# The marking of picks one beat earlier, in front of the next scores, in a routed attention and expert kernel

## The chip, the cores and the metric

The kernel runs on one core of one Trainium2 chip. The metric is the device time of one execution in microseconds. Engines are named as the profile names them: PE is TensorE, DVE is VectorE, ACT is ScalarE, POOL is GpSimd, SP is SyncE.

## The reference

The input is 8 images of 128 channels and 32x32 pixels; each pixel is a token of 128 channels, 8192 tokens in all. After a group norm and a deformable convolution come two blocks on the tokens, and the change lies in the dispatch of the second one, which runs inside the stage of the first one:

```python
t = t + _L1_attn_ref(_ln_t(t), ...)   # 8 heads, window of 65 keys; layer norm, relu(x W_lin), layer norm
t = t + _L1_ffn_ref(_ln_t(t), ...)
# inside the latter, over all 8192 tokens:
logits = xt @ Wr + br                        # 8 experts
probs = softmax(logits); top_p, top_idx = top_k(probs, 2)
weights = top_p / top_p.sum(axis=-1)
# each token goes to its two experts: normalised row -> W1 -> gelu -> W2, summed by weight
```

## The kernel before

The stages follow each other: a front (norm and offsets), the sampling of the convolution, `middle` (attention, its two layer norms, and the dispatch), the experts, and the sum of each token's two rows. Only `middle` is touched.

`middle` splits the tokens into 16 halves of 512 (h = 0 to 15), each of 4 units of 128, and runs a loop over beats t that is written out for each engine apart. Every engine issues its share of beat t in a fixed order, and semaphores join them. In beat t

- PE (order in the loop at L1598) makes the scores of unit t+1 (L1467), turns the output of unit t-2 (L1507), makes the first product of the beat (L1414), turns the powers of unit t (L1480), does the `layers` of the beat (a wait for DVE's L1836 of unit t+1 first; then, depending on t mod 4, L1517, L1521, L1525, L1531, L1537, L1541, L1545), the other products (L1414, L1417, L1421), and the mix of unit t-1 (L1498);
- DVE (loop at L2010) takes the scores of unit t+1 out of PSUM with bias (`soft`: L1836, then the maximum L1842), and does copies of the beat (L1849, L1816, L1822, L1827, L1886, L1891) and the scaling of the mix (L1857, L1859). At the end of the beat stand the steps of the dispatch;
- ACT takes the exponentials of unit t+1 (L1652) in two halves around its `layers` work (L1681, L1685, L1691, L1698, L1705, L1706, L1710, L1714), then roots (L1721, L1725, L1729);
- POOL (loop at L1364) multiplies for the norms (L1370 `xs`, L1377 `z`, L1381 `XA`, L1386), makes the rows to be sent (`rows`: L1340, L1342, two per tile) and sends them with indirect DMAs (L1359).

The beat t belongs to a kind by t mod 4: `xs` of a half falls in a beat with t mod 4 = 0, the choice in t mod 4 = 1.

The dispatch works on groups of halves: `PARTS` holds five groups of two halves (8 tiles of 128 tokens) and then six groups of one half (4 tiles). Five steps of a group are put into beats by `beat_of`: CHOOSE (logits, the 8 sorted values per token, L1918 to L1933), ORDER (`mark`: indices of the maxima L1939, their cast L1942, the two one-hot tables L1946 and their sum L1949), COUNT (PE's sums over tokens, the copy L1954, and POOL's `rows`), PLACE (positions, L1963 to L1999), and WRITE (the sends). For the groups whose last half is below 12, choice falls in beat 21 for the first group, then 29, 37, 45 and 53 for the other pairs, 57 and 60 for the single halves 10 and 11. In `mark` DVE reads only what `choose` wrote. On POOL `rows` of beat t is written behind `z` and `XA` of that beat and ahead of `xs` of the next.

Of the kernel before, what the change touches and what calls it, by code (L numbers as in the profile page):

```python
# [1002 lines left out]
def middle(nc, d, X, XA, const, aw, lay, mid, ew, table, slots, done):  # L1003
# [51 lines left out]
    def turn_beat(h):  # L1055
        return 7 + US * h + (8 if h <= 10 else 7 if h == 11 else 6 if h == 12 else 5)
# [7 lines left out]
    def beat_of(g, what):  # L1064

        last = PARTS[g][-1]
        steps = (0, 1, 2, 3, 4) if last < 12 else (0, 1, 2, 2, 3) if last == 12 else (0, 0, 1, 1, 2)
        return turn_beat(last) + 2 + steps[what]

    def group_at(t, what):  # L1070
        found = [g for g in range(GRP) if beat_of(g, what) == t]
        return found[0] if found else None
# [1371 lines left out]
```

How the kernel before makes its waits and increments, by code:

```python
            @block.scalar  # L145
            def _(act):
                act.wait_ge(cleared, 4)
                act.activation(ahead[:], eps[:], ACT.Sqrt)
                act.wait_ge(avg, 2)
                act.activation(sd[:], p_stat[:, 8:16], ACT.Sqrt, bias=eps[:]).then_inc(rooted, 1)
                act.wait_ge(w_in, 16 * 8)
                act.wait_ge(stat, 5)
                def image(n, j):
                    if not isinstance(n, int) or n >= 2:
                        act.wait_ge(tap_done, n * TD - TD)
                        act.wait_ge(dw_done, n * 2 - 2)
                    act.activation(xnp[j][:, 1:1 + SIDE, 1:1 + SIDE],
                                   X[:, bass.ds(n * PIX, PIX)].rearrange("p (a b) -> p a b", a=SIDE),
                                   ACT.Identity, bias=nb[:, bass.ds(n, 1)],
                                   scale=rs[:, bass.ds(n, 1)]).then_inc(normed, 1)
                    for h in range(2):
                        act.wait_ge(val_done, n * 2 + h + 1)
                        act.activation(
                            VP[:, bass.ds(n, 1), 2 + h * HALF:2 + (h + 1) * HALF, 2:2 + SIDE]
                            .rearrange("p o a b -> p (o a) b"),
                            p_val[h][:].rearrange("p (a b) -> p a b", a=HALF),
                            ACT.Identity, bias=vpb[:]).then_inc(val_out, 1)
# [3 lines left out]
            @block.vector  # L174
            def _(dve):
                dve.wait_ge(w_in, 16 * 8)
                for k in range(PT):
```

## Time and profile before

| | |
|---|---|
| median of 3 runs | 1398.97 us (1395.86 to 1401.28) |
| profiled execution | 1397.11 us, its span 1395.3 us |
| mean granted TensorE clock | 0.92 |
| `middle`, first to last L1836 | 559.9 to 983.8 us, 64 of them |
| busy in the span | PE 83%, DVE 70%, ACT 54%, POOL 52% |

The span is the time from the first to the last instruction. The granted clock is that of TensorE as a part of 2.4 GHz. A beat is read here from one L1836 to the next, since each beat has one: the stretch from L1836 of unit t+1 to that of unit t+2 is called the stretch of beat t.

### The profile page before, as it was taken

The numbers are of one execution on the slowest core, as the hardware profiler recorded it, in microseconds if no ns is written. First come the engines' busy times: TensorE is split into PE (matmuls) and PEld (weight loads), VectorE is DVE, ScalarE is ACT, GpSimd is POOL, SyncE is SP. The second block draws the span as 40 slices with busy tenths as digits, with TensorE's granted clock in tenths as the row PEclk, the third lists the DMA queues.
The fourth block names the chain that finished last, engine by engine and source line by source line (L and its number), as shares of the span: only waits on it lengthen the run. The fifth ranks groups of instructions, "written<-read, shape, count | busy, mean of one in ns | idle before, by whom it ended". The sixth has DMA issues, their size and how long they took to land. (4 is left out here: it accounts for less than half of the span.)

```text
span 1395.3 us, 41344 instructions
## 1 busy us (share of the span) xinstructions
PE 1154.0 (83%) x13398; PEld 775.1 (56%) x13399; DVE 973.0 (70%) x2338; ACT 756.6 (54%) x1970; POOL 719.4 (52%) x844
## 2 busy tenths in 40 slices
PE   3983498989999898899978879887672999999965
PEld 1552144444444444566656556555452999999953
DVE  4996889899898864567777777788664444444425
ACT  1221545455555533578867767676441777777740
POOL 3000287778778784012156645566663555655540
PEclk9997599999999999899999999999755999999985
DMA  3000000000000002221111212112212222222228
GB/s 132 0 0 25 25 1 1 0 0 0 0 0 0 0 1 86 64 47 30 43 46 45 52 32 69 49 48 54 97 38 57 62 67 67 67 68 66 69 85 317
DMA packets 67555, 66.63 MB, mean 48 GB/s; under 512 B 13135, under 2 KB 57167, under 8 KB 67175
## 3 DMA queue, kind: packets, MB, share of 16 engines
q1 hardware_dynamic: 56679, 43.14, 11.4%
q0 software_dynamic: 8448, 17.58, 3.9%
q10 hardware_dynamic: 2304, 4.20, 0.8%
q8 instruction: 85, 1.39, 0.4%
q14 instruction: 39, 0.32, 0.1%
HBM read 29.93 MB, written 23.00 MB: 38 GB/s over the span
## 5 line engine op out<-in xcount | busy, mean ns | idle before, releaser
L2221 ACT ACTIVATE e_hT<-e_ph,e_b 128x128 f32<-128x128 f32 x544 | 155.0, 368 | 77.3 <-PE e_ph L2178 77.3
L1652 ACT ACTIVATE a_E<-a_E,a_nm 128x96 f32<-128x96 f32 x512 | 148.8, 364 | 88.6 <-DVE a_nm L1842 87.0
L474 POOL TENSOR_TENSOR s_pc<-s_wide,VP 128x512 f32<-128x512 f32 x112 | 143.1, 1278 | 61.4 <-ACT s_wide L553 55.4
L707 PE MATMUL s_pbc<-s_AT,s_sel 120*128 120x512 bf16 x400 | 134.7, 387 | 31.7 <-ACT s_wide L553 17.0
L465 POOL TENSOR_TENSOR s_acc<-s_acc,s_pb 128x512 f32<-128x512 f32 x112 | 142.3, 1270 | 22.0 <-DVE s_pb L636 21.5
L2189 PE MATMUL e_py<-e_shared,e_hT 128*128 x1088 | 151.3, 282 | 1.4 <-ACT e_hT L2221 0.8
L718 PE MATMUL s_pout<-s_pa,s_opT 128*128 128x512 f32 x288 | 151.7, 608 | 0.0
L2178 PE MATMUL e_ph<-e_xT,e_w1s 128*128 128x128 f32 x1088 | 148.4, 280 | 0.3 <-DVE e_w1s L2250 0.2
L1359 POOL DMA_INDIRECT slots<-m_pay,m_pos x128 | 126.1, 985 | 41.7 <-issue 40.7
L2159 POOL DMA_INDIRECT picks<-e_yw,e_rows x136 | 135.0, 993 | 22.6 <-POOL e_tick L2157 21.0
L2178 PEld LDWEIGHTS e_ph<-e_xT,e_w1s 128*128 128x128 f32 x1088 | 134.5, 195 | 2.5 <-issue 1.4
L2189 PEld LDWEIGHTS e_py<-e_shared,e_hT 128*128 128x128 f32 x1088 | 132.7, 192 | 5.1 <-issue 3.3
L553 ACT ACTIVATE s_wide<-s_pbc 128x512 f32<-128x512 f32 x112 | 66.4, 593 | 115.7 <-PE s_pbc L707 115.7
L636 DVE TENSOR_TENSOR s_pb<-s_pbc,VP 128x512 f32<-128x512 f32 x144 | 98.3, 683 | 27.8 <-PE s_pbc L707 27.8
L723 PE MATMUL s_pout<-s_pc,s_opT 128*128 128x512 f32 x224 | 114.7, 593 | 0.0
L707 PEld LDWEIGHTS s_pbc<-s_AT,s_sel 120*128 120x128 bf16 x400 | 38.3, 98 | 131.2 <-issue 55.8
L636 DVE TENSOR_TENSOR s_pa<-s_pbc,VP 128x512 f32<-128x512 f32 x144 | 98.5, 684 | 12.3 <-PE s_pbc L707 11.8
L2250 DVE COPY e_w1s<-e_w 128x512 f32 x136 | 59.7, 439 | 67.9 <-issue 67.9
L2256 DVE TENSOR_TENSOR e_yb<-e_py,e_b 128x128 f32<-128x128 f32 x136 | 39.7, 292 | 76.9 <-PE e_py L2189 76.6
L1467 PE MATMUL a_ps<-e_shared,a_Q 32*32 32x96 f32 x4096 | 66.7, 255 | 21.5 <-issue 5.8
L1836 DVE SCALAR_TENSOR_TENSOR a_E<-a_ps,a_bias 128x768 f32<-128x768 f32 x64 | 61.1, 955 | 29.3 <-PE a_ps L1467 29.1
L2157 POOL TENSOR_TENSOR e_tick<-e_tick 1x1 f32<-1x1 f32 x136 | 24.9, 183 | 100.3 <-ACT e_yw L2214 100.2
(271 smaller groups left out, 2408.9 us busy)
## 6 DMA issues: line engine op xcount, KB each, us to landing
a_V<-a_VT SPq DMA_DIRECT2D x176, 68.0 KB, 2.5
e_rows<-slots SPq DMA_DIRECT2D x136, 66.0 KB, 1.8
c_y<-picks SPq DMA_DIRECT2D x16, 512.0 KB, 6.0
X<-in_x SPq DMA_DIRECT2D x8, 512.0 KB, 8.3
out<-c_o ACTq DMA_DIRECT2D x16, 256.0 KB, 5.1
picks<-e_yw,e_rows POOLq DMA_INDIRECT x136, 2.3
e_w<-in_w SPq DMA_DIRECT2D x1, 2048.0 KB, 8.0
slots<-m_pay,m_pos POOLq DMA_INDIRECT x128
```

The lines of the kernel that those rows point to most:

```text
L465: nc.gpsimd.tensor_tensor(acc[j][:], before, prod_b[b % 3][:], ALU.add)\
L474: nc.gpsimd.tensor_tensor(prod_c[k][:].rearrange("p (a b) -> p a b", a=HALF), wide[k][:].rearrange("p (a b) -> p a b", a=HALF), window(n, ...
L636: dve.tensor_tensor(out[:].rearrange("p (a b) -> p a b", a=HALF), p_bc[bank_of["spread", t]][:].rearrange("p (a b) -> p a b", a=HALF), win ...
L707: pe.matmul(p_bc[bank_of["spread", t]][:], sel[:, t % 5, :], AT[j][:, t // 5, :], start=True, stop=True).then_inc(bc, 1)
L718: pe.matmul(p_out[j][:], opT[:], prod_a[a % 3][:], start=(a == 0), stop=False)\
L723: pe.matmul(p_out[j][:], opT[:], prod_c[(j * NC + i) % 2][:], start=False, stop=False)\
L1359: nc.gpsimd.indirect_dma_start(out=slots, out_offset=bass.IndirectOffsetOnAxis(ap=pos[:, c, a + k:a + k + 1].bitcast(U32), axis=0), in_=pa ...
L1652: act.activation(E[t % 2][:, o, :], E[t % 2][:, o, :], ACT.Exp, bias=nm[:, t % 2, o:o + 1]).then_inc(powered, 1)
L2159: nc.gpsimd.indirect_dma_start(out=picks, out_offset=bass.IndirectOffsetOnAxis(ap=rows[j][:, P:P + 1].bitcast(U32), axis=0), in_=yw[j][:], ...
L2178: last = pe.matmul(p_h[j % 2][:, q * P:(q + 1) * P], w1s[j % 2][:, q, :], xT[j % 2][:], start=True, stop=True)
L2189: last = pe.matmul(p_y[j % 2][:, 0:P], hT[j % 2][:, q, :], w2[:, bass.ds(e, 1), q * P:(q + 1) * P].rearrange("p o h -> p (o h)"), start=(q ...
L2221: ins = act.activation(hT[j % 2][:, q, :], p_h[j % 2][:, q * P:(q + 1) * P], ACT.Gelu, bias=b1[:, bass.ds(e, 1), q:q + 1].rearrange("p o h ...
```

## The change

In `beat_of` the step ORDER of groups whose last half is below 12 gets the beat of CHOOSE; COUNT, PLACE and WRITE stay in their beats. In DVE's loop `mark(g)` stands behind `choose(g)`, so it is now issued directly behind it. It concerns seven groups: five of 8 tiles, two of 4.

```diff
     def beat_of(g, what):
 
         last = PARTS[g][-1]
-        steps = (0, 1, 2, 3, 4) if last < 12 else (0, 1, 2, 2, 3) if last == 12 else (0, 0, 1, 1, 2)
+        steps = (0, 0, 2, 3, 4) if last < 12 else (0, 1, 2, 2, 3) if last == 12 else (0, 0, 1, 1, 2)
         return turn_beat(last) + 2 + steps[what]
```

DVE before, from the end of the choice in beat 21 (the first pair) to L1836 of unit 24. Names of tiles: `m_` is the dispatch, `a_` the attention, `l_` its layers.

```order
L1930 MAX m_top<-m_LT 128x8 x8
L1933 TENSOR_TENSOR m_dif<-m_top 128x8
L1836 SCALAR_TENSOR_TENSOR a_E<-a_ps,a_bias 128x768
L1842 TENSOR_REDUCE a_nm<-a_E 128x8
L1816 TENSOR_SCALAR e_shared<-a_pm,a_bk 128x512
L1849 COPY a_PT<-a_pt 96x512
L1827 SCALAR_TENSOR_TENSOR XA<-a_pm,l_boc,XA 128x512
L1857 RECIPROCAL a_rsum<-a_po 128x8
L1859 TENSOR_TENSOR a_O<-a_po,a_rsum 128x128
L1939 MAX_INDEX m_idx<-m_top,m_LT 128x8 x8
L1942 CAST m_fidx<-m_idx 128x16
L1946 TENSOR_TENSOR m_hot<-m_num,m_fidx 128x64 x2
```

DVE now, from the same place.

```order
L1930 MAX m_top<-m_LT 128x8 x8
L1933 TENSOR_TENSOR m_dif<-m_top 128x8
L1939 MAX_INDEX m_idx<-m_top,m_LT 128x8 x8
L1942 CAST m_fidx<-m_idx 128x16
L1946 TENSOR_TENSOR m_hot<-m_num,m_fidx 128x64 x2
L1949 TENSOR_TENSOR m_both<-m_hot 128x64
L1836 SCALAR_TENSOR_TENSOR a_E<-a_ps,a_bias 128x768
L1842 TENSOR_REDUCE a_nm<-a_E 128x8
L1816 TENSOR_SCALAR e_shared<-a_pm,a_bk 128x512
L1849 COPY a_PT<-a_pt 96x512
```

The four lines of `mark` went from behind L1859 of one beat to ahead of L1836 of the same beat; behind L1859 stands now the next L1836. The four other pairs and the two single halves move alike.

On POOL nothing moved. These are its rows around the multiplications that the beats 30 and 32 of the second pair need, before and now; the pair L1340, L1342 stands there 8 times and is shown at its begin and end.

```order
L1377 TENSOR_TENSOR l_z<-l_c2g,l_sq 128x512
L1381 TENSOR_TENSOR XA<-XA,n_nsq 128x512
L1340 TENSOR_SCALAR m_pay<-m_pay,m_inv,m_nb 128x128
L1342 TENSOR_SCALAR m_pay<-m_pay,m_inv,m_nb 128x128
...
L1340 TENSOR_SCALAR m_pay<-m_pay,m_inv,m_nb 128x128
L1342 TENSOR_SCALAR m_pay<-m_pay,m_inv,m_nb 128x128
L1370 TENSOR_TENSOR l_xs<-XA,l_sq 128x512
```

The order of PE, ACT and SP is the same before and now too.

## Rows read from the trace of the kernel before

**Rows 1.** Page, part 1: busy time of each engine.

```profile
PE 1154.0 (83%) x13398; PEld 775.1 (56%) x13399; DVE 973.0 (70%) x2338; ACT 756.6 (54%) x1970; POOL 719.4 (52%) x844
```

**Rows 2.** Windows, second pair: beats 29 to 32; length, busy by engine, clock.

```profile
core 0: us, PE busy (x) PEld busy (x) DVE busy (x) ACT busy (x) POOL busy (x), PEclk, DMA share, GB/s
745.77:751.78 6.01, 5.63 (x151) 4.09 (x150) 4.85 (x18) 4.99 (x14) 2.08 (x3) 1.00 0.17 50
751.78:761.17 9.39, 6.85 (x153) 4.29 (x151) 8.25 (x28) 5.71 (x16) 2.95 (x4) 1.00 0.36 83
761.17:767.71 6.54, 5.54 (x143) 4.73 (x144) 4.16 (x10) 4.37 (x13) 6.54 (x16) 0.74 0.00 0
767.71:777.68 9.97, 8.08 (x156) 4.80 (x156) 8.26 (x34) 5.93 (x17) 3.05 (x4) 1.00 0.01 3
```

**Rows 3.** Timeline, DVE, beat 30: start, duration, in brackets the wait before.

```profile
751.78 0.95 DVE L1836 SCALAR_TENSOR_TENSOR a_E<-a_ps,a_bias 128x768 f32<-128x768 f32 x1
...
757.08 0.08 DVE L1939 MATCH_VALUE_LOAD m_idx<-m_top,m_LT 128x8 f32 x1
...
758.29 1.23 DVE L1942 CAST m_fidx<-m_idx 128x16 f32<-128x16 uint32 x1
759.55 1.39 DVE L1946 TENSOR_TENSOR m_hot<-m_num,m_fidx 128x64 f32<-128x64 f32 x2
```

**Rows 4.** Timeline, POOL, beats 30 to 32, second pair.

```profile
758.22 1.26 POOL L1377 TENSOR_TENSOR l_z<-l_c2g,l_sq 128x512 f32<-128x512 f32 x1 [9.77 <-ACT l_sq L1725]
759.45 1.25 POOL L1381 TENSOR_TENSOR XA<-XA,n_nsq 128x512 f32<-128x512 f32 x1
...
767.60 0.44 POOL L1342 TENSOR_SCALAR m_pay<-m_pay,m_inv,m_nb 128x128 f32<-128x128 f32 x1
768.01 1.27 POOL L1370 TENSOR_TENSOR l_xs<-XA,l_sq 128x512 f32<-128x512 f32 x1
```

**Rows 5.** Timeline, DVE, fifth pair, beat 54, where POOL has no L1381.

```profile
931.70 0.08 DVE L1939 MATCH_VALUE_LOAD m_idx<-m_top,m_LT 128x8 f32 x1
...
932.91 0.86 DVE L1942 CAST m_fidx<-m_idx 128x16 f32<-128x16 uint32 x1
933.80 0.48 DVE L1946 TENSOR_TENSOR m_hot<-m_num,m_fidx 128x64 f32<-128x64 f32 x2
```

**Rows 6.** Line L1942 over the run: ns min/median/max, starts, forms.

```profile
L1942 DVE CAST m_fidx<-m_idx x11: 171/216/1255, 699.1 to 1042.9; 128x8 f32<-128x8 uint32 x6, 128x16 f32<-128x16 uint32 x5
```

**Rows 7.** Timeline, PE, second pair: beats 31 and 32.

```profile
762.17 1.13 PE L1521 MATMUL a_ps<-l_sq,k_ones 128*128 128x512 f32 x2 [3.54 <-DVE a_E L1836]
763.13 1.92 PE L1531 MATMUL a_ps<-m_both_w,X 128*128 128x136 f32 x8
...
770.36 1.02 PE L1525 MATMUL a_ps<-l_xs,l_ling 128*128 128x512 f32 x2
```

**Rows 8.** Timeline, POOL `xs` of the first and the fifth pair.

```profile
709.55 1.27 POOL L1370 TENSOR_TENSOR l_xs<-XA,l_sq 128x512 f32<-128x512 f32 x1 [0.78 <-ACT l_sq L1721]
...
941.20 1.27 POOL L1370 TENSOR_TENSOR l_xs<-XA,l_sq 128x512 f32<-128x512 f32 x1
```

**Rows 9.** Timeline, PE L1525 of the first and the fifth pair.

```profile
712.17 1.02 PE L1525 MATMUL a_ps<-l_xs,l_ling 128*128 128x512 f32 x2
...
942.62 1.10 PE L1525 MATMUL a_ps<-l_xs,l_ling 128*128 128x512 f32 x2 [0.45 <-POOL l_xs L1370]
```

**Rows 10.** Windows, the stretches of the count: first pair, fifth pair.

```profile
701.90:709.51 7.61, 6.62 (x143) 5.20 (x144) 4.16 (x9) 4.52 (x13) 6.87 (x16) 0.56 0.01 2
...
934.46:940.21 5.75, 4.10 (x143) 3.32 (x144) 3.95 (x9) 3.78 (x12) 5.75 (x13) 1.00 0.07 16
```

**Rows 11.** Timeline, PE, fifth pair, ahead of the count.

```profile
935.46 1.13 PE L1521 MATMUL a_ps<-l_sq,k_ones 128*128 128x512 f32 x2 [2.19 <-DVE a_E L1836]
936.42 1.09 PE L1531 MATMUL a_ps<-m_both_w,X 128*128 128x136 f32 x8
```

**Rows 12.** Timeline, PE scores of unit 60 (marking of half 10), DVE's L1836 behind.

```profile
960.19 0.95 PE L1467 MATMUL a_ps<-e_shared,a_Q 32*32 32x96 f32 x64 [0.46 <-ACT l_sq L1710]
...
961.55 0.95 DVE L1836 SCALAR_TENSOR_TENSOR a_E<-a_ps,a_bias 128x768 f32<-128x768 f32 x1
```

## Prediction

> **What bounds the kernel now.** The page's busy times come first: PE is the busiest engine, 83% of the span, and DVE 70% [rows 1], but those shares mix stages, and the edit touches only the steps of seven groups in `middle`. So I cut the stage into the stretches between two L1836, since every beat waits for that instruction, and put the windows of the stretches side by side. In the second pair the reader is to see four stretches of 6.01, 9.39, 6.54 and 9.97 us [rows 2]: choice, marking, count, placing. In the marking and placing stretches DVE is busy 8.25 and 8.26 us; it is DVE's work behind L1836, in one line with the next L1836, that makes them long. In the choice stretch it is busy 4.85 us of 6.01 and the L1836 that ends it begins with no wait in brackets [rows 3]: the scores were there already. The timelines of one beat then show who waits for whom.
>
> **Why the marking is long now.** From the first L1939 at 757.08 to the next L1836 at 761.17 the marking takes 4.09 us [rows 2, 3]. The cast takes 1.23 us and the two one-hot operations 1.39, while in another group the same kind of cast takes 171 ns [rows 6]. The reason is beside it on POOL: L1377 runs from 758.22 to 759.48, L1381 from 759.45 to 760.70 [rows 4]. The cast ends at 759.52 with L1377, and the one-hot tables end when L1381 has ended. In the fifth pair POOL has only the first of the two; there the cast takes 0.86 us and the tables 0.48 [rows 5]. The Trainium skill (SBUF — State Buffer, Who interferes with whom) calls the port pair of VectorE and GpSimd an exclusive lock, where whoever starts second blocks for the whole instruction; by that rule, the trace agrees.
>
> **The change, part 1: the marking itself.** In the choice beat POOL is quiet: between the last send and L1377 it idles 9.77 us in the second pair [rows 4]. So there the marking should take what it takes without POOL. From the fifth pair: 1.21 us from 931.70 to the cast, 0.20 for a cast free of POOL (0.17 for the small form, a little more for twice the columns) [rows 6], and 0.66 from the tables to the L1836 with which the next stretch begins, at 934.46 [rows 5, 10]. Together 2.07 us; bounds are this and 4.09, should POOL not be the reason. The choice stretch becomes 6.01 + 2.07 = 8.1 us, since the L1836 behind it had its scores and nothing covers the 2.07. The marking stretch loses 4.09 of DVE, to 5.3 us; the scores then decide it, and I take 5.4. The first half of the sum alone would be 13.5 us against 15.4, a gain of 1.9.
>
> **Part 2: the count stretch.** PE now idles 3.54 us before L1521 because L1836 is late by the marking, and then runs L1531's 8 matmuls in 1.92 us [rows 7] where the fifth pair, after an idle of 2.19 us, has 1.09 [rows 11]. The granted clock of the stretch is 0.74 of 2.4 GHz (0.56 in the first pair), so part of it ran at 1.2 GHz, against 1.00 in the fifth [rows 2, 10]. With the marking in the choice beat PE idles about 1.6 us there, less than 2.19, and should stay at full clock; the count stretch goes from 6.54 towards the 5.75 of the fifth pair [rows 10], I take 6.0 since its writes into X now meet L1381. Up to here DVE and PE would be 2.4 us ahead of before in the second pair.
>
> **Part 3: where it is given back.** The moved L1836 is also the start of a chain that does not get shorter: L1836, ACT's exponentials, L1710, L1725, then on POOL L1377, L1381, sixteen rows of the dispatch, and `xs`. L1377 starts 758.22 - 751.78 = 6.44 us behind L1836 and waits for L1725 alone; from there POOL works without a gap until `xs` ends at 769.28 [rows 3, 4]. All of it is work in POOL's order, and none of it was waiting for the marking. So it moves by the full 2.07 us, to 771.35. PE's L1525 of beat 32 needs `xs`; it begins now at 770.36, right behind its neighbour, with `xs` there for 1.08 us [rows 4, 7]. In the fifth pair, where L1525 waits for it, it begins 0.15 us behind the end of `xs` [rows 8, 9]. With that lag L1525 of the second pair begins at 771.5, 1.1 us later than before, however early DVE and PE are. The same sum for the others: the first pair's `xs` had waited 0.78 us for ACT, so it ends 2.07 - 0.78 later, at 712.1, and L1525 moves from 712.17 to 712.3, 0.1; the third and fourth, worked out in the same way, come to 0.9 and 1.0; in the fifth nothing is free and it is the full 2.1 [rows 8, 9]. Together 5.2 us later for the five pairs.
>
> What is queued behind L1525 on PE is the product for L1816 and the mix, and DVE's whole placing (the 9.97 stretch) waits for them, so this lateness reaches the next L1836 in full. What PE and DVE gained in parts 1 and 2 becomes idle time ahead of L1525: L1836 of the placing beat would come at 745.77 + 19.5 = 765.3, PE is ready for L1525 2.65 us behind it as it is now (770.36 - 767.71), at 767.9, and idles until 771.5, 3.6 us [rows 2, 7].
>
> **Part 4: the clock.** The 3.54 us of idle ahead of L1521 in the second pair are followed by a lower clock; 3.6 us ahead of L1525 should be too. From the start of L1521 to the end of L1531 the second pair takes 2.88 us and the fifth 2.05 [rows 7, 11]: 0.8 us more. The first pair, with its clock of 0.56, bounds the price from above: its count stretch is 7.61 - 5.75 = 1.86 us longer than the fifth's [rows 10]. The lower bound for a pair is nothing, if the clock stays up. I take 1.3, between 0.8 and 1.86, for each of four pairs, and 0.5 for the fifth, whose idle is shorter because no L1517 stands there: 5.7 us. The clock price of the old place is no saving, because the path no longer runs through it. The Trainium skill (TensorE: Matmul & The Clock Gate, HAM oscillation) says that a PE that waits between bursts is throttled again and pays at every burst; by that rule the sum has these 5.7 us, by the fifth pair's row, where 2.19 us of idle cost nothing, it has none of them.
>
> **Part 5: the single halves 10 and 11.** Their marking has 4 tiles and is free of POOL's multiplications, so it costs about the same 1.15 us in both places (half of 1.21, 0.17, and some 0.35). Before, it lay at the end of a stretch whose scores ended at 961.14, 0.4 us ahead of L1836, and these scores wait for ACT's L1710 [rows 12], which hangs on the L1836 before and moves with it. So little of the 1.15 comes back: 0.7 us lost for half 10, 0.3 for half 11. I take 1.0.
>
> **Sum.** 5.2 + 5.7 + 1.0 = 11.9 us, on the profiled execution 1397.1 + 11.9 = 1409.0 us, on the median 1398.97 + 11.9 = 1410.9. The two starting points differ by 1.9; I say 1410. The tail of the stage waits for DVE's placing of the last groups, so the lateness is carried to the experts and not absorbed.
>
> **Rivals.**
> - *The clock stays up.* Then part 4 is nothing, and the change costs 5.2 + 1.0 = 6.2 us: 1405. For it: idles of 2.19 us cost nothing [rows 11]. Against: 3.54 us did cost, and the idle here is as long as that.
> - *Faster: `xs` does not decide.* If POOL's rows end in time for L1525, the pairs keep the gain of parts 1 and 2: 6.01 + 9.39 + 6.54 = 21.94 becomes 8.1 + 5.4 + 6.0 = 19.5, 2.4 us for each of four pairs, 0.5 for the fifth, less 1.0 for the halves: 9 us, 1389. The point from which this decides is `xs` ending before about 767.8 in the second pair, 3.6 us earlier than I work out. For it speaks only that the old path ran through the marking; against it stands the margin of 1.08 us between `xs` and L1525.
> - *The marking stays long.* If the cast and the tables are slow for a reason that goes with them, each pair costs 4.09 in place of 2.07, 2 us more along the POOL chain: 11.9 + 10 = 22, 1420. Against: the fifth pair and the 171 ns cast.
> - *Nothing is to be seen.* The moved work lands in slack that I overlook and the two sides cancel: 1399.
>
> **How the numbers follow.** The forecast (slower by 12) 0.48, clock stays up 0.21, marking stays long 0.08, nothing 0.11, faster 0.12. The likeliest one's own range is 1407 to 1414 (clock price of 0.8 to 1.86 in four pairs, and the starting point). The range for 8 in 10 goes from 1400 to 1417: it leaves out the faster case and most of the long marking. Half a per cent, 7 us, is about what a measurement of this kernel can tell from no change. Slower by more than that: nearly all of the forecast, the long marking, and a small part of the clock case, 0.60; within it, 0.27; faster, 0.13.
>
> **What would show it.** In the changed profile: L1942 of the pairs at about 0.2 us and the marking near 2.1; stretches of about 8.1, 5.4 and 6.0 us; PE's longest idle moved from ahead of L1521 to ahead of L1525, ended by POOL's `xs`, some 3.6 us in four pairs; a clock below 1 in the placing stretch and 1.00 in the count stretch. I am wrong if L1525 of the pairs shows no wait, or if L1377 starts less than 6 us behind the moved L1836.

## The result, and the profile of the changed kernel

The changed kernel takes 1414.66 us, the median of 4 runs (1412.21 to 1415.98), against 1399.01 us of the kernel before in 4 runs (1395.86 to 1401.28): ratio 1.0111, interval 1.0087 to 1.0136. It is slower. Its profiled execution took 1415.98 us, span 1414.2 us, where the one before had 1397.11 and 1395.3. It was measured again later, on two chips (below), with ratios of 1.0075 and 1.0085.

The busy times of the engines, from part 1 of the page after, answer to [rows 1]. PE is busy 7 us longer in a span that is 19 us longer, and the others no longer than before. So the time is waiting, and some PE work at a lower clock.

```profile
PE 1161.3 (82%) x13398; PEld 773.9 (55%) x13399; DVE 971.0 (69%) x2338; ACT 756.5 (53%) x1970; POOL 719.2 (51%) x844
```

The windows of the changed kernel come next. Each row is the stretch from one L1836 to the next: choice, marking, count, placing and the one behind it, of the first pair and then of the second, and last the placing of the fifth pair. The columns are those of [rows 2].

```profile
core 0: us, PE busy (x) PEld busy (x) DVE busy (x) ACT busy (x) POOL busy (x), PEclk, DMA share, GB/s
687.04:695.04 8.00, 7.26 (x160) 5.09 (x158) 6.70 (x39) 5.18 (x14) 0.00 (x0) 1.00 0.12 28
695.04:700.68 5.64, 4.63 (x135) 2.65 (x136) 4.40 (x8) 3.67 (x11) 0.00 (x0) 1.00 0.48 111
700.68:706.95 6.27, 5.17 (x152) 4.16 (x153) 5.14 (x9) 5.92 (x17) 5.41 (x8) 1.00 0.03 7
706.95:721.63 14.68, 10.01 (x156) 5.22 (x156) 8.26 (x33) 6.28 (x17) 6.69 (x14) 0.88 0.00 1
721.63:729.41 7.78, 6.74 (x142) 4.53 (x143) 3.68 (x7) 3.96 (x11) 4.20 (x6) 0.78 0.17 46
749.37:757.08 7.71, 6.85 (x159) 4.89 (x157) 6.71 (x39) 5.07 (x14) 1.22 (x2) 1.00 0.20 53
757.08:762.56 5.48, 4.47 (x135) 2.56 (x136) 4.41 (x8) 3.51 (x11) 0.00 (x0) 1.00 0.46 107
762.56:769.22 6.66, 5.41 (x152) 4.22 (x153) 5.14 (x8) 6.22 (x17) 5.70 (x9) 1.00 0.01 3
769.22:782.01 12.79, 8.42 (x156) 4.59 (x155) 8.26 (x34) 6.06 (x17) 6.75 (x13) 1.00 0.01 3
...
950.00:962.04 12.04, 7.86 (x152) 4.54 (x152) 9.27 (x38) 6.01 (x18) 4.83 (x10) 0.86 0.01 3
```

In the second pair 6.01, 9.39, 6.54 and 9.97 us became 7.71, 5.48, 6.66 and 12.79 [rows 2]. The first three stretches together are shorter, 19.85 against 21.94, and the placing stretch takes that back and more, with as much DVE work as before (8.26 us). The count stretches now have a clock of 1.00, where 0.74 and 0.56 stood [rows 2, 10]; the 0.88 of the first pair's placing stretch is new.

Why the marking got short is seen on DVE, end of the choice beat of the second pair (start, duration):

```profile
755.13 0.08 DVE L1939 MATCH_VALUE_LOAD m_idx<-m_top,m_LT 128x8 f32 x1
...
756.34 0.17 DVE L1942 CAST m_fidx<-m_idx 128x16 f32<-128x16 uint32 x1
756.55 0.36 DVE L1946 TENSOR_TENSOR m_hot<-m_num,m_fidx 128x64 f32<-128x64 f32 x2
...
757.08 0.95 DVE L1836 SCALAR_TENSOR_TENSOR a_E<-a_ps,a_bias 128x768 f32<-128x768 f32 x1
```

Cast 0.17 us and tables 0.36, where [rows 3] have 1.23 and 1.39. The line L1942 over the whole run now has no long case left (ns minimum, median, maximum), which answers to [rows 6]:

```profile
L1942 DVE CAST m_fidx<-m_idx x11: 171/174/286, 694.3 to 1060.2; 128x8 f32<-128x8 uint32 x6, 128x16 f32<-128x16 uint32 x5
```

Where it went is seen on POOL and PE in the same pair. First POOL, which answers to [rows 4]; the sixteen rows of the dispatch lie without a gap where the dots stand.

```profile
763.52 1.26 POOL L1377 TENSOR_TENSOR l_z<-l_c2g,l_sq 128x512 f32<-128x512 f32 x1 [12.63 <-ACT l_sq L1725]
764.75 1.26 POOL L1381 TENSOR_TENSOR XA<-XA,n_nsq 128x512 f32<-128x512 f32 x1
...
773.28 1.25 POOL L1370 TENSOR_TENSOR l_xs<-XA,l_sq 128x512 f32<-128x512 f32 x1
```

Then PE, which answers to [rows 7]; in brackets the idle time before and what ended it.

```profile
758.09 1.13 PE L1541 MATMUL a_ps<-l_sq,k_ones 128*128 128x512 f32 x2 [1.24 <-DVE a_E L1836]
...
764.78 1.10 PE L1521 MATMUL a_ps<-l_sq,k_ones 128*128 128x512 f32 x2 [1.11 <-ACT l_sq L1674]
765.71 1.09 PE L1531 MATMUL a_ps<-m_both_w,X 128*128 128x136 f32 x8
...
774.59 1.13 PE L1525 MATMUL a_ps<-l_xs,l_ling 128*128 128x512 f32 x2 [2.61 <-POOL l_xs L1370]
```

L1377 starts 763.52 - 757.08 = 6.44 us behind the moved L1836, as before, and `xs` 16.20 us behind it, before 16.23. So POOL's chain has shifted as a whole in this pair. The wait of 3.54 us ahead of L1521 is down to 1.11, and a wait of 2.61 us stands ahead of L1525, ended by `xs`. In the five pairs it is 2.79, 2.61, 2.78, 2.69 and 2.59 us. The first and the fifth pair, again PE's timeline, show it with the longer products of a lower clock (2.08 and 1.74 us, where the second pair has 1.13); they answer to [rows 9].

```profile
712.55 2.08 PE L1525 MATMUL a_ps<-l_xs,l_ling 128*128 128x512 f32 x2 [2.79 <-POOL l_xs L1370]
...
954.54 1.74 PE L1525 MATMUL a_ps<-l_xs,l_ling 128*128 128x512 f32 x2 [2.59 <-POOL l_xs L1370]
```

**The balance.** From L1836 of unit 22 (the first choice) to that of unit 63 the kernel took 297.4 us before and 311.4 now. Split by stretches, the sum over the five pairs:

| us | choice + marking + count | placing | all stretches outside the pairs |
|---|---|---|---|
| before | 109.2 | 48.8 | 139.4 |
| changed | 99.0 | 68.2 | 144.2 |

The change gains 10.2 us in front and loses 19.4 in the placing stretches. The rest of the span's growth (18.9 - 14.0 = 4.9 us) lies ahead of unit 22 and behind unit 63; the spans of three profiles of the changed kernel, 1414.2, 1406.8 and 1414.6, differ by more than that.

### The profile page after: what moved, and what is told of

Same layout as the page of the kernel before. It is cut to its first block and busy times, and to the rows that moved or that the text cites. A ratio compares the mean times of both kernels' runs of the same rounds, so it can differ in the third digit from the quotient of the medians.

```text
span 1414.2 us, 41344 instructions
## 1 busy us (share of the span) xinstructions
PE 1161.3 (82%) x13398; PEld 773.9 (55%) x13399; DVE 971.0 (69%) x2338; ACT 756.5 (53%) x1970; POOL 719.2 (51%) x844
## 3 DMA queue, kind: packets, MB, share of 16 engines
q8 instruction: 85, 1.39, 0.4%
## 5 line engine op out<-in xcount | busy, mean ns | idle before, releaser
L474 POOL TENSOR_TENSOR s_pc<-s_wide,VP 128x512 f32<-128x512 f32 x112 | 143.1, 1277 | 61.2 <-ACT s_wide L553 55.1
L636 DVE TENSOR_TENSOR s_pa<-s_pbc,VP 128x512 f32<-128x512 f32 x144 | 98.4, 683 | 12.3 <-PE s_pbc L707 11.8
L1836 DVE SCALAR_TENSOR_TENSOR a_E<-a_ps,a_bias 128x768 f32<-128x768 f32 x64 | 61.1, 955 | 33.1 <-PE a_ps L1467 31.7
L1377 POOL TENSOR_TENSOR l_z<-l_c2g,l_sq 128x512 f32<-128x512 f32 x13 | 16.5, 1268 | 122.9 <-ACT l_sq L1725 122.9
```

What stands on the lines that cost most here:

```text
L474: nc.gpsimd.tensor_tensor(prod_c[k][:].rearrange("p (a b) -> p a b", a=HALF), wide[k][:].rearrange("p (a b) -> p a b", a=HALF), window(n, ...
L636: dve.tensor_tensor(out[:].rearrange("p (a b) -> p a b", a=HALF), p_bc[bank_of["spread", t]][:].rearrange("p (a b) -> p a b", a=HALF), win ...
```

## The experiments

Twelve measurements follow, of ten kernels: the changed one was measured twice more and the fastest one twice. Each stands beside the kernel before on the same chip, which took 1402.89 us there for e1 to e4, 1401.29 for e5 to e8 and 1401.77 for e9 to e12. Where an expectation names a time, it counts from 1399 us, so its ratio is the better comparison. Where a kernel has lines added ahead of an instruction, that instruction's line number is 3 higher: L1528 is then L1525, L1839 is L1836, L1984 is L1981. The table splits each profile as above.

| kernel | ratio to before, interval | front three | placing | outside |
|---|---|---|---|---|
| before | | 109.2 | 48.8 | 139.4 |
| changed | 1.0111 (1.0087 to 1.0136) | 99.0 | 68.2 | 144.2 |
| changed, again (e5) | 1.0075 (1.0047 to 1.0102) | 98.7 | 66.0 | 142.8 |
| changed, third (e12) | 1.0085 (1.0059 to 1.0112) | 99.1 | 67.7 | 145.9 |
| only the pairs moved (e6) | 1.0047 (1.0029 to 1.0064) | 99.4 | 67.4 | 143.0 |
| changed, PE filled (e3) | 1.0033 (1.0015 to 1.0051) | 99.4 | 62.7 | 147.3 |
| changed, rows late (e1) | 1.0018 (1.0004 to 1.0031) | 99.5 | 56.6 | 150.7 |
| changed, rows early (e7) | 0.9956 (0.9936 to 0.9975) | 100.1 | 48.4 | 145.2 |
| before, rows late (e2) | 1.0077 (1.0058 to 1.0096) | 110.7 | 56.8 | 145.5 |
| before, rows early (e9) | 1.0002 (0.9982 to 1.0021) | 108.0 | 48.5 | 143.1 |
| marking early in its beat (e4) | 0.9963 (0.9942 to 0.9983) | 90.2 | 66.5 | 138.8 |
| the same, PE filled (e10) | 0.9964 (0.9945 to 0.9983) | 89.9 | 62.5 | 143.6 |
| marking early, rows early (e8) | 0.9881 (0.9856 to 0.9906) | 92.5 | 48.5 | 144.8 |
| the same again (e11) | 0.9881 (0.9856 to 0.9907) | 92.7 | 48.4 | 141.2 |

The last column moves by several us between profiles of one kernel, so it is no evidence for an edit by itself. Part of it goes with the clock. In the two profiles of the fastest kernel (e8, then e11), the four stretches behind the first pair's placing take 29.91 us at a mean clock of 0.83 and 26.13 us at 1.00:

```profile
716.43:746.34 29.91, 26.84 (x577) 17.68 (x578) 17.88 (x43) 19.51 (x54) 18.50 (x19) 0.83 0.23 60
716.20:742.33 26.13, 22.59 (x577) 15.01 (x578) 17.93 (x43) 19.25 (x54) 18.54 (x19) 1.00 0.26 69
```

### Take POOL's rows away from `xs`: one beat later

The theory was that the sixteen rows ahead of `xs` turn the gain into a wait. The rival was that the marking's new place costs by itself. Two kernels put the rows of the pairs directly behind `xs`, one with the change and one without:

```diff
                         nc.gpsimd.tensor_tensor(xs[:], tokens(h), sq1[:], ALU.mult).then_inc(scaled1, 1)
+                    g = group_at(t - 1, COUNT)
+                    if g is not None and len(PARTS[g]) > 1:
+                        rows(g)
...
                     g = group_at(t, COUNT)
-                    if g is not None:
+                    if g is not None and len(PARTS[g]) == 1:
                         rows(g)
```

> The change, and POOL's sixteen rows of each pair issued one beat later, directly behind the multiplication xs instead of ahead of it. Theory (the lateness comes through POOL: L1836 moved by the marking, then L1725, L1377, L1381, sixteen rows, xs, L1525): xs ends some 7 us earlier, L1525 no longer waits for it, the clock stays at 1.00 in the placing stretch, stretches of about 8.0, 5.5, 6.4 and 10.0 us, and the gain of the marking without POOL is kept: 1389 to 1397 us, below the kernel before. Rival (the longer choice stretch, or the marking itself, makes the kernel slower, POOL only follows): the time stays at 1410 to 1416.

> The kernel before with the same later place of POOL's rows, marking where it was. Theory: before the change xs was ready about 1 us ahead of L1525 in four pairs and waited for in the fifth alone, so moving the rows gives next to nothing: 1396 to 1399 us. Rival (the later rows help by themselves, so that e1 proves nothing on the change): 1385 to 1393.

Measured: 1404.51 us against 1402.89, and 1413.81. Both missed: neither lies at or below the kernel before. The wait was removed as the theory said. In the first of them, timelines of POOL and PE in the second pair, `xs` waits for ACT alone and L1528 for nothing:

```profile
768.51 1.27 POOL L1370 TENSOR_TENSOR l_xs<-XA,l_sq 128x512 f32<-128x512 f32 x1 [3.56 <-ACT l_sq L1724]
...
771.17 1.02 PE L1528 MATMUL a_ps<-l_xs,l_ling 128*128 128x512 f32 x2
```

But its placing stretches take 11.7 to 11.8 us in four pairs, not 9.97. The DVE and POOL timelines beside each other, still the first kernel and the second pair, show what is new in them:

```profile
776.39 1.42 DVE L1980 TENSOR_TENSOR m_base_row<-m_total,m_region 128x8 f32<-128x8 f32 x1
...
776.32 0.47 POOL L1342 TENSOR_SCALAR m_pay<-m_pay,m_inv,m_nb 128x128 f32<-128x128 f32 x1
776.75 1.03 POOL L1389 TENSOR_TENSOR n_nsq<-XA 128x512 f32<-128x512 f32 x1
```

The kernel with late rows and the old marking has the same on the next such operation:

```profile
782.44 1.35 DVE L1984 TENSOR_TENSOR m_total<-m_total,m_scan 128x8 f32<-128x8 f32 x1
...
782.73 1.03 POOL L1389 TENSOR_TENSOR n_nsq<-XA 128x512 f32<-128x512 f32 x1
```

In the kernel before this operation takes 0.16 us:

```profile
775.28 0.16 DVE L1981 TENSOR_TENSOR m_total<-m_total,m_scan 128x8 f32<-128x8 f32 x1
```

An addition of 8 columns takes 1.35 to 1.42 us in place of 0.16, and ends when POOL's multiplication ends (777.81 and 777.78; 783.79 and 783.76). The scans beside POOL's rows take 0.29 to 0.31 us in the second kernel in place of 0.19 to 0.21; in the first kernel one scan (0.30) and two copies (0.34 and 0.30, free 0.17 and 0.18) are longer. The addition alone gives 1.26 us of the 1.8, and these small delays the rest. So the late rows moved the collision of [rows 3] from the marking into the placing, which lies on the path. The Trainium skill (SBUF — State Buffer, Who interferes with whom) says that a VectorE instruction with two SBUF inputs contends with a GpSimd instruction that reads SBUF, and that issue order decides who blocks. On the first point the trace agrees: the additions that wait have two SBUF inputs. On the order it does not as recorded: they start 0.36 and 0.29 us ahead of POOL's multiplication, yet end with it. POOL's row before it was still running, and whether that matters isn't shown.

### One beat earlier, with and without the change

The edit is the mirror of the last one: `rows` of a pair stand ahead of L1377 of the marking beat, where POOL had idled. They need only what the choice wrote.

```diff
+                    g = group_at(t + 1, COUNT)
+                    if g is not None and len(PARTS[g]) > 1:
+                        rows(g)
                     g = group_at(t, COUNT)
-                    if g is not None:
+                    if g is not None and len(PARTS[g]) == 1:
                         rows(g)
```

> The change, and POOL's sixteen rows of each pair issued one beat earlier, ahead of L1377, in the time in which POOL waits for ACT (they read what the choice left, and nothing of the marking). Theory (the loss came through rows between L1377 and xs): xs ends 7 us earlier relative to L1377, L1525 does not wait, its idle and the fall of the clock are gone, and the placing meets no rows of POOL, which cost 1.8 us per pair where they were late. What is not kept of the gain is what the marking pays if POOL's rows now lie beside it. Stretches 8.0 to 9.5, 5.6, 6.3, 10.0: 1385 to 1396 us by the first measurement's scale, ratio 0.990 to 0.998. Rival (the longer choice stretch itself costs the time): ratio 1.007 to 1.012.

> The kernel before, with POOL's sixteen rows of a pair written one beat earlier, ahead of L1377 of the marking beat, and the marking where it was. It tells how much of what the change with early rows gained (0.9956) belongs to the rows alone. Theory: the POOL chain did not decide the kernel before (L1525 of the second pair waited for nothing there), so rows early alone give nothing; the pairs' marking stays long (cast 1.2, tables 1.4 us) and the count stretch keeps its lower clock. The rows now lie beside DVE's choice and L1836, which costs 0.1 to 0.4 us a pair, as in the changed kernel with early rows (choice stretch 8.38 against 8.00). Units 22 to 63 then take 297 to 299.5 us and the ratio is 1.000 to 1.003. Rival: the early rows free something for the kernel before too (the fifth pair, whose L1525 waited 0.45 us for xs, and the placing of the fifth pair), and the whole gain is theirs: units 22 to 63 take 293.5 to 295 us, ratio 0.995 to 0.997; the moved marking then gives nothing at all.

Measured: 1394.4 us with the change, ratio 0.9956, and 1401.58 against 1401.77 without it, ratio 1.0002. With the change, POOL and then PE in the second pair:

```profile
754.79 0.44 POOL L1342 TENSOR_SCALAR m_pay<-m_pay,m_inv,m_nb 128x128 f32<-128x128 f32 x1
757.84 1.27 POOL L1377 TENSOR_TENSOR l_z<-l_c2g,l_sq 128x512 f32<-128x512 f32 x1 [2.61 <-ACT l_sq L1728]
...
763.89 1.27 POOL L1370 TENSOR_TENSOR l_xs<-XA,l_sq 128x512 f32<-128x512 f32 x1 [3.56 <-ACT l_sq L1724]
...
766.14 1.02 PE L1528 MATMUL a_ps<-l_xs,l_ling 128*128 128x512 f32 x2
```

Both ratios fell where the theories had them (0.990 to 0.998 and 1.000 to 1.003); units 22 to 63 of the second took 299.6 us, 0.1 above its range. This settles the main question. With POOL's rows out of the way the placing stretches are back at 48.4 us, and the front keeps 9.1 of its 10.2 us. Without the change the rows' place is worth nothing, since the rows were not what the old path ran through. The change and the rows together gain; each alone costs or gives nothing. The late rows agree: there too the kernel with the change has a ratio 0.6% below the one without, 1.0018 against 1.0077.

In the second of these kernels the rows end at 759.40, ahead of the cast and the tables, but L1377 and L1381 lie beside these, and the marking stays long, as in [rows 3]:

```profile
760.28 0.94 DVE L1945 CAST m_fidx<-m_idx 128x16 f32<-128x16 uint32 x1
761.26 1.37 DVE L1949 TENSOR_TENSOR m_hot<-m_num,m_fidx 128x64 f32<-128x64 f32 x2
...
759.93 1.27 POOL L1377 TENSOR_TENSOR l_z<-l_c2g,l_sq 128x512 f32<-128x512 f32 x1 [0.53 <-ACT l_sq L1728]
```

So it is POOL's two multiplications, and not its rows, that stretch the marking to some 4 us.

### What the idle ahead of L1525 costs in clock

Three products of the same size (L1526, into the bank that L1525 then writes anew) are put ahead of PE's wait for `xs`:

```diff
+                        if h < LATE and group_at(t - 1, COUNT) is not None:
+                            for _ in range(3):
+                                pe.matmul(p_s[:, 0], center[:], raw(h), start=True, stop=True)
                         pe.wait_ge(scaled1, h + 1)
                         pe.matmul(p_s[:, 0], ling[:], xs[:], start=True, stop=True).then_inc(layered, 1)
```

> The change, and in the placing beat of each pair three more products of 512 columns on PE into the bank that L1525 writes, issued ahead of its wait for xs; they fill 2.6 us of an idle of 2.6 to 2.8 us and their result is overwritten. Theory (of the 15.6 us lost, about 5.8 are the clock that falls in that idle: from L1525 to the next L1836 it takes 9.08, 7.42, 8.98, 8.59, 7.50 us after, against 7.32 four times and 6.53 before): the five intervals go back to 7.3 and 6.5, clock 1.00 in the placing stretches, the kernel at 1406 to 1410. Rival (the longer intervals have another cause than the clock): 1413 to 1417, with intervals as they are.

Measured: 1408.26 us against 1402.89, ratio 1.0033, below the three of the unfilled change (1.0075 to 1.0111), though its interval touches that of one of them. The expected 1406 to 1410, counted from 1399, is a ratio of 1.005 to 1.008, so the ratio fell by more than was expected. PE in the second pair, then the window of its placing stretch:

```profile
770.41 2.74 PE L1526 MATMUL a_ps<-X,k_center 128*128 128x512 f32 x6
773.37 1.12 PE L1528 MATMUL a_ps<-l_xs,l_ling 128*128 128x512 f32 x2 [0.22 <-POOL l_xs L1370]
```

```profile
767.82:780.78 12.96, 10.86 (x162) 5.80 (x161) 8.25 (x33) 6.22 (x17) 6.92 (x13) 1.00 0.01 3
```

From L1525 to the next L1836 it takes 7.41, 7.41, 7.42, 7.42 and 6.55 us in the five pairs, where the change took 9.08, 7.42, 8.98, 8.59 and 7.50. `xs` is as late as ever, and only the clock price is gone: the placing stretches take 62.7 us in place of 68.2. Over the whole of units 22 to 63 the profiles do not show the gain: 309.4 us here, and 311.4, 307.5 and 312.6 in the three of the unfilled change, as the stretches outside the pairs took 147.3.

> The changed kernel itself, on the same chip as the three kernels beside it, so that these are read against it: 1.0087 to 1.0136 of the kernel before, as in its own measurement. Stretches and clock as in its trace.

> The changed kernel a third time, beside the three others and on the same chip as they. The clock price behind the wait for xs differed between its two profiles (four pairs paid in the first, two in the second). Expected is a ratio between the two measured, 1.0075 and 1.0111, and two to four pairs whose L1525 to the next L1836 takes 8.6 to 9.1 us while the others take 7.4. A profile with none or with five of them would say that the price hangs on something that these runs don't hold fixed.

Measured: 1411.84 us, ratio 1.0075, below the expected range, and 1414.34 us, ratio 1.0085, inside it. The five intervals are 7.42, 8.75, 7.42, 9.07, 6.53 in the first repetition and 7.42, 8.90, 8.85, 9.03, 6.71 in the second. Two pairs of the first, PE's L1525 and then the windows of the placing stretches, show that the same idle has two outcomes:

```profile
773.11 1.28 PE L1525 MATMUL a_ps<-l_xs,l_ling 128*128 128x512 f32 x2 [2.78 <-POOL l_xs L1370]
...
833.57 1.12 PE L1525 MATMUL a_ps<-l_xs,l_ling 128*128 128x512 f32 x2 [2.79 <-POOL l_xs L1370]
```

```profile
767.52:781.86 14.34, 9.82 (x156) 5.28 (x156) 8.32 (x33) 6.29 (x17) 6.97 (x14) 0.88 0.01 2
827.96:840.99 13.03, 8.36 (x156) 4.73 (x156) 8.26 (x34) 6.30 (x17) 6.99 (x14) 1.00 0.01 3
```

Idles of 2.78 and 2.79 us were followed by a clock of 0.88 and of 1.00, and by intervals of 8.75 and 7.42 us. Over the five profiles in which L1525 waits (the change three times, only the pairs, marking early) the four longer pairs make 20 cases with idles of 2.33 to 2.79 us: 14 of them took 8.19 to 9.55 us to the next L1836, 6 took 7.41 or 7.42. So the price is paid in some pairs and not in others, and against 7.42 it is 0.8 to 2.1 us, 1.5 in the mean of the 14. What decides it, these runs don't show.

### The single halves

Only the pairs are moved, halves 10 and 11 stay. The edit is shown against the kernel before:

```diff
-        steps = (0, 1, 2, 3, 4) if last < 12 else (0, 1, 2, 2, 3) if last == 12 else (0, 0, 1, 1, 2)
+        steps = (0, 0, 2, 3, 4) if last < 10 else (0, 1, 2, 3, 4) if last < 12 else (0, 1, 2, 2, 3) if last == 12 else (0, 0, 1, 1, 2)
```

> The change for the five pairs alone; the marking of the single halves 10 and 11 stays one beat behind the choice. In the traces of before and after the L1836 of unit 58 is 12.4 us later relative to unit 0, the 5 beats with the two halves add 1.7. Theory (the pairs carry the loss): 12 to 14 us above the kernel before, ratio 1.008 to 1.011, L1836 of unit 63 about 1.7 us earlier than in the changed kernel. Rival (the halves and the tail behind them carry a large part, since POOL sends without a gap there): 6 to 9 us above the kernel before.

Measured: 1406.67 us against 1401.29, ratio 1.0047, beside 1.0075 for the whole change on the same chip. That is 5.4 us, and both guesses missed: the theory had 12 to 14 us and the rival 6 to 9. From unit 58 to unit 63 it takes 33.7 us, against 36.3 in the change there; before 34.7, and 36.4 in the change's first profile. That is 1.7 to 2.6 us by these profiles, but kernels whose halves are not moved range up to 36.6 there (e2). Clearer is the one stretch that holds the choice of half 11, from unit 61 to 62: 10.0 to 10.7 us in the six profiles with moved halves, 8.2 to 9.1 in the eight without. The two ratios lie 0.28% or 4 us apart, with intervals that overlap, so the timed runs do not fix a size.

### The marking early in its own beat, and the fastest version

If POOL's two multiplications are what makes the marking long, it can also leave them by standing earlier in its own beat, where DVE has slack. It goes between L1849 and L1827, and the step table is that of before.

```diff
+                    g = group_at(t, ORDER)
+                    if g is not None and PARTS[g][-1] < 12:
+                        mark(g)
                     h = turned_at(t)
                     if h is not None:
                         fetch(h)
...
                     g = group_at(t, ORDER)
-                    if g is not None:
+                    if g is not None and PARTS[g][-1] >= 12:
                         mark(g)
```

> The kernel before, with the marking of the seven groups left in its beat but issued behind the copy L1849 and ahead of L1827, so that it no longer lies beside POOL's L1377 and L1381, and no longer directly ahead of the next L1836. Theory: the marking takes about 2.0 us in place of 4.1 because POOL is idle there, the L1836 ahead of it is not moved, so neither is the POOL chain; the marking stretch falls from 9.4 to about 6.8 us, the count stretch keeps clock 1.00, and xs decides how much is kept, about 1 us in each of four pairs and up to 2 in the first: 1391 to 1396 us. Rival (the marking's length belongs to its instructions, not to POOL): it stays at 4 us and the kernel at 1398 to 1402.

Measured: 1397.96 us against 1402.89, ratio 0.9963, inside the 0.994 to 0.998 that the expected 1391 to 1396 us are of 1399. DVE's marking in the second pair is free of POOL:

```profile
752.98 0.18 DVE L1942 CAST m_fidx<-m_idx 128x16 f32<-128x16 uint32 x1
753.19 0.36 DVE L1946 TENSOR_TENSOR m_hot<-m_num,m_fidx 128x64 f32<-128x64 f32 x2
```

and PE's L1525 waits for `xs` as in the change:

```profile
766.18 2.07 PE L1525 MATMUL a_ps<-l_xs,l_ling 128*128 128x512 f32 x2 [2.79 <-POOL l_xs L1370]
```

The front three stretches fall to 90.2 us, 19 less than before, and the placing stretches rise by 17.7. Here L1836 ahead of POOL's chain has not moved, so `xs` is no later than before, and L1525 of the second pair can come 1.1 us earlier (766.18 less 742.65, where the choice stretch begins: 23.5 us; before 770.36 - 745.77 = 24.6). That is the slack of 1.08 us which the prediction read, and the rest of the gain still ends as a wait for `xs`.

> The marking early inside its own beat (between L1849 and L1827), and three products of the L1525 kind put ahead of PE's wait for xs in the pairs. Without the products this kernel had L1525 wait 2.6 to 2.8 us for xs and lost clock behind it in three of five pairs (L1525 to the next L1836 7.41, 9.55, 8.19, 8.77, 6.53 us). Theory, that the idle ahead of L1525 costs the clock: with PE filled these five become 7.3 to 7.5 (fifth 6.5) us, so units 22 to 63 take 295.5 - 4.3 = 291.2 us, at most 292, and the ratio to before is about 0.993. Rival: the clock falls behind these stretches for another reason (work of the placing stretch itself), then the five intervals stay as uneven as they were, and the ratio stays 0.996.

Measured: 1396.25 us against 1401.77, ratio 0.9964. The five intervals were as the theory had them, 7.41, 7.42, 7.41, 7.42 and 6.45 us, and the placing stretches 4.0 us shorter than without the filling. The total missed: units 22 to 63 took 296.0 us, not 291.2, since the stretches outside the pairs took 4.8 us more, and the ratio did not move either. The windows from unit 58 to 63, unfilled (e4) and then filled (e10), show the largest part of it:

```profile
947.90:980.81 32.91, 23.03 (x717) 16.87 (x718) 27.03 (x105) 21.41 (x64) 24.87 (x31) 1.00 0.25 67
945.89:981.62 35.73, 27.97 (x717) 20.38 (x718) 27.05 (x104) 22.09 (x64) 26.60 (x33) 0.79 0.23 64
```

Behind the first four placing stretches the clock is 0.94, 1.00, 1.00 and 0.94 unfilled and 0.94 four times filled, and over all of units 22 to 63 it is 0.96 and 0.95. So the low clock is gone from the placing stretches, but not from the stage: in the filled profile it stands in the stretches between the pairs and behind them. Whether the filling causes that, one profile of each doesn't show.

The last step puts both together, the marking early in its beat and the rows one beat earlier.

> The marking in its old beat but ahead of L1827 (as in e4), and POOL's rows of the pairs one beat earlier. In e4 L1525 waited 2.6 to 2.8 us for xs in four pairs and the clock fell in three. Theory: with xs free of the rows the wait and the fall are gone; the marking may meet the last rows of POOL and take up to 1.5 us longer; stretches of 6.0, 6.5 to 8, 6.0, 10: ratio 0.983 to 0.993. Rival (POOL's rows beside DVE's steps of the choice and marking cost what they free): ratio 0.994 to 0.999, like e4.

> The fastest version once more, marking early inside its own beat and POOL's rows of the pairs one beat earlier, on another chip beside the kernel before: a repetition of its ratio, 0.9881 [0.9856, 0.9906] in the first measurement. Expected is 0.986 to 0.991, and units 22 to 63 at 285.8 us within 1 us. Were the first ratio an accident of one chip, it would come out at 0.994 or above.

Measured: 1384.44 us against 1401.29 and, the same kernel on another chip (the last words of its label do not describe it), 1384.55 against 1401.77. Both ratios are 0.9881, with intervals 0.9856 to 0.9906 and 0.9856 to 0.9907. Both ratios are as expected; units 22 to 63 took 282.4 us in the second profile, where 285.8 within 1 us was expected, and the difference is all outside the pairs. It beats the kernel before and the changed one. DVE, POOL and PE in the second pair of the first:

```profile
756.67 0.45 DVE L1945 CAST m_fidx<-m_idx 128x16 f32<-128x16 uint32 x1
...
758.79 1.27 POOL L1377 TENSOR_TENSOR l_z<-l_c2g,l_sq 128x512 f32<-128x512 f32 x1 [0.40 <-ACT l_sq L1728]
...
765.39 1.29 POOL L1370 TENSOR_TENSOR l_xs<-XA,l_sq 128x512 f32<-128x512 f32 x1 [4.10 <-ACT l_sq L1724]
...
767.46 1.02 PE L1528 MATMUL a_ps<-l_xs,l_ling 128*128 128x512 f32 x2
```

The cast takes 0.45 us beside POOL's rows, more than 0.18 and far less than the 1.23 beside L1377, and the whole marking 2.5 us, and `xs` waits for ACT 4.1 us. The front gives 16.7 us and the placing stretches stay at 48.5.

## Why the prediction was right, and what in it was not

The forecast was 1410, slower by 12 us, and it came out at 1414.66, slower by 15.7 in the first measurement and by 10.6 and 12.6 in the two others. The mechanism is shown by the pair of kernels with early rows: what the change gains in front is lost because `xs` stands behind POOL's rows.

- **Part 1, the marking.** Right. It takes 1.95 us (755.13 to 757.08), forecast 2.07; the marking stretch 5.48, forecast 5.4. The choice stretches grew by 1.7 to 2.0 us, a little less than 2.07.
- **Part 2, the count stretch.** Right in what happens: the idle ahead of L1521 fell to 1.11 us and the clock is 1.00. Its term was mis-sized: 6.0 us forecast, 6.66 measured, against 6.54 before. L1521 starts 2.2 us behind its L1836, held by ACT, where it was 1.0 [rows 2, 7], so in this pair the later start used up what the clock gave. The first pair gained 1.3 us (7.61 to 6.27); in the five pairs the three stretches gained 10.2 us together, where 10.1 follow from the forecast's terms.
- **Part 3, what is given back.** Right in its chain, and the constant 6.44 us from L1836 to L1377 held. Its term was mis-sized: L1525, counted from the L1836 that begins the choice stretch, came later by -0.26, 0.63, 0.63, 0.71 and 1.66 us, 3.4 together and not 5.2. Of the 1.8 us between them, 1.0 is the choice stretch, which grew by less than 2.07; 0.5 is the chain from L1836 to the end of `xs`, which ran 0.05 to 0.14 us faster than it was taken to; 0.4 is the lag from `xs` to L1525, 0.05 us in four pairs and not the 0.15 of the fifth. The idle ahead of it was forecast at 3.6 us and is 2.6 to 2.8, from the same causes and the longer count stretch.
- **Part 4, the clock.** The size fits, 5.8 us against 5.7, but partly by luck. The argument was that an idle as long as 3.54 us must cost; the idle was 2.6 to 2.8, between the two rows that the prediction had, and it cost in three of four long pairs and the fifth. Of the 5.8, about 0.1 us a pair stands in pairs at full clock too (7.42 where 7.31 stood), and so is not the clock's. The two repetitions paid 3.4 and 5.1 us. A fixed 1.3 per pair was the wrong form: it is 0.8 to 2.1 or nothing. The Trainium skill (TensorE: Matmul & The Clock Gate, HAM oscillation) describes a PE whose waits between bursts send it back to the low clock, so that each next burst starts cold. The trace agrees in 14 of the 20 long pairs and not in the other 6.
- **Part 5, the single halves.** Mis-sized: 1.0 forecast, 1.7 in this profile. Half 10 was put at 0.7 and came out at nothing; half 11 was put at 0.3 and came out at 1.8.
- **What the sum did not have.** The stretches behind the placing of the pairs took 3.1 us more. One of them has a clock of 0.78, but the kernels' columns outside the pairs range from 138.8 to 150.7 us and 143.1 stands even in one that is as fast as the kernel before. So it isn't shown that the change causes them, and the sum put them at nothing.

The balance of this profile is 3.4 + 5.8 + 1.7 + 3.1 = 14.0 us from unit 22 to unit 63. The term by term sum of 11.9 was near the measured time partly because the lateness was put too high and the later stretches at nothing.

Of the rivals, a clock that stays up was put at 6.2 us; the filled kernel, whose placing stretches keep a clock of 1.00, is 5.4 us above its kernel before. The rival that ended faster named `xs` as the point that decides, and the early rows show it: 6.9 us below the kernel before, where it had 9. The long marking did not come.

## What to carry to other kernels

When a step moves ahead of an instruction that two chains start from, work out both: the one that loses the step, and the one that now starts later and stands in another engine's queue. A stall removed ahead of a join is worth only the slack of the join's other input, here 1.08 us, and work on that other queue has to move with it. Before work is put into an idle place of one engine, look at what the other engine of the pair DVE and POOL does there.

## What the runs showed of the hardware

- DVE operations of 8 columns took 1.35 and 1.42 us beside a POOL multiplication of 512 columns, and 0.16 without it. Beside POOL's scaling rows (L1340, L1342) a scan took about 0.1 us more and the cast 0.45 us. The price goes with the POOL operation more than with DVE's size. The rows are both another kind of operation and shorter (0.44 us against 1.03 to 1.27), and these runs don't part the two.
- PE idles of almost equal length, 2.78 and 2.79 us in one execution, were followed by a mean clock of 0.88 and 1.00 in the stretch. An idle of 2.19 us [rows 11] cost nothing, and one of 3.54 did [rows 7]. Products put into the idle kept the clock at 1.00 in the placing stretch in all eight long pairs in which they stood, while over units 22 to 63 it was 0.95 with them and 0.96 without them (e10, e4).
- The price of a fall lies directly behind the idle. In the first pair L1525 to L1816 took 3.68 us in place of 1.91, 1.8 us more, and the interval to the next L1836 9.08 in place of 7.31, the same 1.8.
